# ScalarE copies transposed probabilities ahead of the slot's exponential instead of behind it

**Trace summary.** The page is one execution under the profiler, slowest core; times in us unless marked ns, Lnnn a source line. Parts: engine busy times, 40 slices in busy tenths (PEclk is TensorE's granted clock), DMA queues, the critical chain, the costliest instruction groups (busy, mean ns, idle before and its releaser), DMA issues.

```text
span 229.3 us, 4647 instructions; the slowest of 8 cores (225.7 to 229.3 us)
## 1 busy us (share of the span) xinstructions
PE 212.9 (93%) x1478; PEld 161.0 (70%) x1478; DVE 169.6 (74%) x438; ACT 154.2 (67%) x361; POOL 94.2 (41%) x101
## 2 busy tenths in 40 slices
PE   7999999997996999999999996899999997998994
PEld 7988888765655886687668664776686665676774
DVE  2862048999997569958977898369969998657463
ACT  2357267567957586898878869756689679858320
POOL 2545633079208701494467409920665090111000
PEclk9999999997697999999999999589999999999999
DMA  6995985785654783195789678998380899500013
GB/s 150 319 265 133 195 244 200 177 209 130 153 124 98 179 200 79 34 214 134 171 185 209 180 165 169 211 286 206 91 204 33 189 230 229 178 1 3 0 50 136
DMA packets 17783, 36.48 MB, mean 159 GB/s; under 512 B 3552, under 2 KB 3808, under 8 KB 17632
## 3 DMA queue, kind: packets, MB, share of 16 engines
q1 hardware_dynamic: 17760, 36.19, 64.0%
HBM read 10.49 MB, written 2.10 MB: 55 GB/s over the span
## 4 chain that ended last, share of the span: by engine, by line
PE 72%; DVE 15%; issue 6%; ACT 5%; POOLq 0%; POOL 0%; DVEq 0%; ACTq 0%
PE proj_ps L497 23%; PE s_ps L601 12%; PE t_ps L609 11%; PE o_ps L645 10%; PE proj_ps L576 6%; DVE ring L741 5%; PE o_ps L654 3%; DVE turned L753 3%; ACT ring L903 2%; PE s_ps L576 2%; PE s_ps L497 2%; ACT pT L909 1%; PE t_ps L619 1%; DVE stats L696 1%; PE s_ps L515 1%
## 5 line engine op out<-in xcount | busy, mean ns | idle before, releaser
L903 ACT ACTIVATE ring<-ring,neg_max 128x512 f32<-128x512 f32 x128 | 92.0, 719 | 32.6 <-DVE neg_max L741 32.3
L741 DVE CUSTOM_DVE_ANT_0 ring<-s_ps,adj_sb 128x512 f32<-128x512 f32 x128 | 84.0, 677 | 17.5 <-PE s_ps L601 17.5
L601 PE MATMUL s_ps<-qk_stack 96*128 96x512 f32 x128 | 59.0, 476 | 3.2 <-DVE neg_max L741 3.2
L609 PE MATMUL t_ps<-ident,ring 128*128 128x128 f32 x288 | 45.7, 284 | 6.8 <-ACT pT L909 5.9
L609 PEld LDWEIGHTS t_ps<-ident,ring 128*128 128x128 f32 x288 | 36.2, 146 | 18.4 <-ACT ring L903 9.4
L753 DVE STREAM_TRANSPOSE turned<-ring 128x512 f32<-128x512 f32 x56 | 38.0, 697 | 0.0
L758 DVE COPY pT<-t_ps 128x512 f32<-128x512 f32 x25 | 17.3, 690 | 23.7 <-PE t_ps L609 23.5
L601 PEld LDWEIGHTS s_ps<-qk_stack 96*128 96x128 f32 x128 | 24.4, 197 | 14.6 <-DVE neg_max L741 9.0
L1036 POOL COPY swapped<-turned 32x1024 f32<-32x1024 f32 x28 | 29.0, 1037 | 2.8 <-POOL oT_lo L1011 0.5
L909 ACT ACTIVATE pT<-t_ps 128x512 f32<-128x512 f32 x39 | 22.6, 580 | 6.6 <-PE t_ps L609 6.6
L903 ACT ACTIVATION_READ_ACCUMULATOR ring<-ring,neg_max 128x1 f32 x128 | 24.1, 189 | 0.0
(11 more groups left out here) (114 smaller groups left out, 364.1 us busy)
## 6 DMA issues: line engine op xcount, KB each, us to landing
qk_stack<-qk_parts SPq DMA_DIRECT2D x96, 128.0 KB, 2.4
swapped<-turned SPq DMA_DIRECT2D x84, 128.0 KB, 2.4
rows<-in_x SPq DMA_DIRECT2D x8, 256.0 KB, 5.7
adj_sb<-in_adj SPq DMA_DIRECT2D x8, 256.0 KB, 4.1
v_first<-in_x SPq DMA_DIRECT2D x8, 256.0 KB, 4.9
out<-v_first SPq DMA_DIRECT2D x7, 256.0 KB, 2.9
turned<-in_wv SPq DMA_DIRECT2D x1, 1024.0 KB, 9.1
wo_stage<-in_wo SPq DMA_DIRECT2D x4, 256.0 KB, 6.3
```

What stands on the lines that cost most here:

```text
L601: nc.tensor.matmul(s_ps[:, g % (AHEAD + 1), :], stack[:, 0, j, nt * P:(nt + 1) * P], stack[:, 1, j, :], start=True, stop=True).then_inc(sc ...
L609: mm = nc.tensor.transpose(t_bank("p", g)[:, m * P:(m + 1) * P], ring[:, g % RING, m * P:(m + 1) * P], ident[:, :])
L741: nc.vector.tensor_tensor_reduce(ring[:, g % RING, :], s_ps[:, g % (AHEAD + 1), :], adj_sb[:, nt, :], -2.0, 3e38, ALU.add, ALU.min, neg_ma ...
L903: nc.scalar.activation(ring[:, g % RING, :], ring[:, g % RING, :], ACT.Exp, bias=neg_max[:, g % UNITS:g % UNITS + 1], scale=-1.0, accum_ou ...
```

**Starting point.**

- time, median of 3: 230.76 us (230.74 to 230.92)
- span of the profiled core 7: 229.3 us (225.7 to 229.3 over the cores)
- mean granted TensorE clock, core 7: 0.962 (dies: 0.974 and 0.981)
- TensorE busy: 212.9 us, 93%
- VectorE busy: 169.6 us, 74%
- ScalarE busy: 154.2 us, 67%
- GpSimd busy: 94.2 us, 41%
- chain that ended last: PE 72%, DVE 15%, issue 6%, ACT 5%
- exponential, L903: 128 times, 719 ns each
- copy of transposed probabilities by ScalarE, L909: 43 times, of these 39 into `pT`, 580 ns each

**Reference program.**

```python
def _L0_gnn_ref(x, spatial_encoding, edge_encoding, Wq, Wk, Wv, Wo):
    B, N, D = x.shape                      # 16, 512, 512; 16 heads of 32
    q = split_heads(x @ Wq.T); k = split_heads(x @ Wk.T); v = split_heads(x @ Wv.T)
    bias = (spatial_encoding + edge_encoding)[:, None]
    a = jnp.einsum('bhnd,bhmd->bhnm', q, k) * D ** (-0.5) + bias
    row_nonzero = jnp.any(a != 0, axis=-1, keepdims=True)
    a = jnp.where(row_nonzero, a, -jnp.inf)
    p = jax.nn.softmax(a, axis=-1)
    p = jnp.where(jnp.isnan(p), 0.0, p)
    o = jnp.einsum('bhnm,bhmd->bhnd', p, v)
    return o.transpose(0, 2, 1, 3).reshape(B, N, D) @ Wo.T

h = jnp.maximum(_layernorm(x, axis=-1), 0.0)
x = x + _L0_gnn_ref(h, adj, adj, Wq, Wk, Wv, Wo)
```

**Modification.** In ScalarE's loop over the slots the call that copies the transposed probabilities of unit slot-4 moves ahead of the call that takes the exponential of unit slot. Both calls, their waits and their semaphores are as they were, and no other engine's list is touched.

```diff
@@ -942,10 +942,10 @@
             copy_v(0, 2)
             copy_v(0, 3)
             for slot in range(SLOTS + CU + PER):
+                if 0 <= slot - COPY_LAG < SLOTS and not by_blocks(slot - COPY_LAG) and copied_by_act(slot - COPY_LAG):
+                    copy_pT(slot - COPY_LAG)
                 if slot < SLOTS:
                     exponentials(slot)
-                if 0 <= slot - COPY_LAG < SLOTS and not by_blocks(slot - COPY_LAG) and copied_by_act(slot - COPY_LAG):
-                    copy_pT(slot - COPY_LAG)
                 for k in range(KT):
                     if slot == ROUND_WO_AT[k]:
                         round_wo(k)
```

**Effect.** Change in run time: -1.3%.

The kernel after takes 228.04 us against 230.84 us, the medians of four runs each. Runs in which the cores of one die showed a much lower clock (243.95 us here, 249.51 and 249.08 us in two of the experiments) count in the medians but not in the ratios: the ratio is 0.9867, with a 95% interval of 0.9836 to 0.9897, which is 2.4 to 3.8 us less, 3.1 us in the middle.

What follows compares the result with a forecast made beforehand. TensorE was taken to bound most of the span. Gains of 0.7 us at 141, 0.7 at 144, 1.2 from 187 to 192 and 0.3 at 210, 2.9 at most, about halved to 1.4, gave 229.4 us against 230.76 (range 228.2 to 231.0).

Steps and rivals of the forecast that it cites:

- About half will be taken back, 1.4 us remain: Whole kernel: VectorE's work and TensorE's fixed order take back about half of at most 2.9 us, leaving 1.4 us.
- The early waits bring nothing: Between 46 and 59 us, about 2 of the 5.9 us of copy waits bring nothing, as VectorE sets the pace.
- Held exponentials are hidden: Where ScalarE waited for transpositions (4 times, 6.6 us), exponentials now wait too; needed three slots later, they should cost nothing.

**Why the forecast had the direction right and the gain too small.**

**The main cause.** TensorE stood idle for ScalarE's copies out of the two transposition banks, and each of those copies stood behind an exponential of 0.72 us that TensorE needed only three slots later. With the copy first these waits fell from 5.9 to 1.8 us. Counted between the score matmuls of fixed units, with the clock at full, the change takes 2.23 us out. With the copy first everywhere but in slots 76 to 83 the kernel took 228.98 us against 231.05 beside it (ratio 0.9919): that is the larger part of the gain of 3.1 us (ratio 0.9867), and 2.2 us of shorter distances in units 104 to 127 less 0.33 us given back there make up nearly all of it. That a repeated bubble on TensorE can mean too little PSUM for the next tile is what the Trainium skill says, in Perfetto Trace Analysis, Optimization Strategy; here the traces agree, with nine such waits for two banks before and three after, and the banks came free earlier without another bank.

**"About half will be taken back, 1.4 us remain": this step failed.** The forecast took up to 2.9 us from the waits and halved it for VectorE's work and the fixed order of TensorE's list. The measured gain is 3.1 us. The discount was one figure for the whole kernel, and it fits neither of the two places that it was taken from:

- From 187 to 192 us and at 210 us the forecast had 1.5 us ahead of the discount. Units 104 to 127 gained 0.70, 0.48 and 1.02 us and lost 0.33 us, 1.87 us in all. Nothing was to be deducted. The last stage was undersized: on core 5 it held a wait of 0.25 us for one copy and of 0.41 us for another (a row of its own, outside the 5.9 us), and the units with these waits became 0.42 and 0.60 us shorter.
- Around 141 and 144 us the forecast had 0.7 us for each of two waits ahead of the discount. That counted one gain twice. Units 76 to 80 did gain 0.70 us, but the two copies stayed 2.41 us apart: the second came just as much earlier as TensorE did, and TensorE waited 0.88 us for it before and 0.87 us after. Then units 80 to 92 gave 0.60 us back, most of it to GpSimd: its low half of an output weight came no earlier, and TensorE waited 0.55 us for it where it hadn't waited before. The work itself gained 0.1 us there.

**What the forecast didn't count: the clock.** The forecast has no term for it. With the copy first in slots 76 to 83 alone, the kernel took 229.57 us against 231.05 (ratio 0.9943, 0.9925 to 0.9961), 1.3 us less, though its full-clock distances gained only 0.10 us. In the profiled executions with the copies of those slots behind the exponential, 8 of 16 cores had a half-clock stretch that began between 143.4 and 144.9 us; with them first, 1 of 24 (and one more that began at 153 us). Each of the 8 cost its core 1.35 to 2.85 us, and the time is that of the slowest core; the mean span of all cores fell by 0.25 us only. What TensorE did beforehand differs as little as this: it stood idle for 1.48 us and then again for 0.88 us before, and for 0.77 and 0.88 us after. Not every core with the longer idle time lost the clock, so the idle time makes the fall likely and does not fix it. The Trainium skill, in TensorE: Matmul & The Clock Gate, A second HAM failure mode: psum-queue depth-cycling (HAM is its name for the block that gates this clock), tells of a kernel whose brief idle times between groups of matmuls, from cycling through PSUM banks, swing the clock between its two levels; the traces here agree in that 1.48 and 0.88 us of idle time stood ahead of or around a fall from 1.00 to 0.5 and back, on half of the cores.

**"The early waits bring nothing": right.** VectorE is 90% busy or more between 46 and 59 us before and after, and units 16 to 32, which run there, took 28.3 us before and 28.4 us after, by the median of the cores. TensorE waited there four times for ScalarE's copies before, 1.8 us in all; after, it waits twice for VectorE's copies instead, 0.93 and 0.94 us. 0.26 us not forecast came out of the first 16 units.

**"Held exponentials are hidden": right as far as the traces show.** ScalarE's waits for transpositions grew from 6.6 to 12.1 us, and the stretch from the last score matmul to the start of TensorE's last matmul stayed at 13.50 us. Units 104 to 108 took 0.33 us more, but by another path that the forecast didn't have: a small VectorE instruction took 0.55 us instead of 0.17 where GpSimd's cast had started 0.09 us ahead of it, on 16 of 16 cores, and on none of the 24 where the cast started 0.10 us behind. With the copy first but waiting for the slot's maximum as well, the cast starts behind again and that loss is 0. Waiting so cost more than it saved (1.68 us gained instead of 2.23).

What stays open: why half of the cores with the longer idle time keep the full clock, and, since the clock of the executions without a profile is known only as a mean for each core, how exactly the 1.3 us divide among its stretches. The one near 144 us is not alone in making the slowest cores: with the copy first everywhere but there, none of 24 spans had a mean clock of 0.962 or less either, though 24 are few where before had 15 in 120.

**What to carry to other kernels.**

When an engine's in-order slot holds a copy that frees a bank and a computation needed only slots later, put the copy first; look in the timeline at what stood right ahead of each copy that the other engine waited for, and stage by stage at what stands ahead of it after the move. Two waits in a row are one gain and not two, if the copies that end them stay as far apart as they were. Size such a change by the distance between marks that both kernels share, on every core, and keep stretches at the lower clock apart from it. Don't take one discount for the whole kernel. Where the granted clock falls behind an idle time of TensorE, shortening that idle time can bring the slowest core more than its own length.

**What the runs showed that was not expected.**

The clock as above: taking 0.7 us off a 1.5 us idle time was worth 1.3 us to the slowest core, where the work gained 0.10 us.

Earlier progress ran into a transfer. After, TensorE reaches the product with the exchanged probabilities before their exchange has landed on some cores; core 0 of after, by TensorE's timeline:

```profile
194.03 1.93 PE L645 MATMUL o_ps<-swapped,rows 128*32 128x256 f32 x32 [1.09 <-DMA swapped<-turned]
```

On core 5 of before the same product waits for nothing:

```profile
194.19 1.93 PE L645 MATMUL o_ps<-swapped,rows 128*32 128x256 f32 x32
```

In units 116 to 120 the cores of before agree within 0.03 us; those of after lie between 0.2 us less and 1.0 us more. So the gain of the last chunk is partly lost again on single cores. Such scatter isn't new: in units 84 to 92 core 1 of before took 1.7 us more than the other cores. How much of it reaches the time of the slowest core no run shows.
